# Two-layer sequence model on eight cores: packed words loaded and unpacked among the last tiles of x, zeros written one part per feature tile

## The chip, the cores and the metric

The kernel runs on the 8 cores of one Trainium2 chip. Each core takes one of the 8 batch rows (2048 tokens of 1024 features) through the whole model; the cores exchange nothing. The metric is the device time of the slowest core, in microseconds (us).

Engine names: PE multiplies matrices (PEld loads its weights), DVE is the vector engine, ACT the scalar engine, POOL the GpSimd engine, SP the engine that mostly issues DMAs. "SPq", "POOLq" and "ACTq" are the DMA issues of these engines.

## The reference

Four blocks follow each other, each added to its input and layer-normed: a gated scan, a ternary linear layer, an attention with relative positions, and a two-layer windowed attention with a gated feed-forward. The change touches the first two only:

```python
aiv = x @ W_aiv                       # 1024 -> 3 * 1024
a = sigmoid(a_proj + decay_bias);  i = sigmoid(i_proj)
s = sqrt(max(1 - a*a, 1e-8)) * (i * v)
h = chunked_scan(a, s)                # chunks of 64 tokens
x = layernorm(x + h @ W_mix + b_mix)
enc = (packed_weight[None, :] >> [0, 2, 4, 6]) & 3      # four quarters of the ternary weight
w = (enc - 1) * weight_scale
x = layernorm(x + quantised(x) @ w.T + bias)
```

The attention later needs a zeroed region in device memory (`sc_qre`); the first stage writes these zeros.

## The kernel before

The kernel is a row of stages. Each engine has its own written-out program in a stage, the engines meet at a barrier at its end, and semaphores order them in between. The order on an engine, and on the queue of DMAs that it issues, is the order of the code.

The first stage (`stage_scan`) begins with x. SP loads it as 16 tiles of 128 tokens (L122). PE transposes each tile in two halves (L170) into PSUM; ACT copies the first half to bf16 (L201), DVE the second (L308, "eviction" below, numbered 0 to 15). When all are copied, PE goes through 8 feature tiles j; for each it makes three products, called a(j), i(j) and v(j), of 32 matmuls each (L188). Two halves of PSUM, `pm` and `pb`, take them in turn, so i(j) must wait until DVE has used v(j-1) (semaphore `iv_out`, from L247). POOL loads the weights of tile j+2 when v(j) is done (L136, two buffers), and two tiles of W_mix with it (L154).

Per feature tile DVE runs `clip_decay` (L241), `run_decay` (a scan, L256), `signal` (L247 and L250) and `states` (L263 to L288), and ACT the sigmoids, roots, logarithms and exponentials. Between the last eviction and `clip_decay(0)` DVE has three pieces of work that belong to later stages or to the scan:

- `mask`: two memsets (L310, L312), read by the scans.
- unpacking: four instructions (L317), each of which takes one pair of bits out of the packed words `pk` into a buffer `tern`; POOL turns each into a quarter of the ternary weight `wq` (L141, "ternary" 0 to 3). There are two buffers, so unpack 2 waits for ternary 0 and unpack 3 for ternary 1.
- `bias_rows` (L295 to L302): b_mix split into three bf16 rows, nine short instructions after two memsets.

The packed words are 1 MB in 1 KB pieces and are issued by SP behind all 16 tiles of x; b_mix, copied to 128 partitions (0.5 MB), comes behind them. SP then waits for v(2) and issues the zeros:

```python
q.wait_ge(v_mm, 3)
for par in range(2):
    for r in range(4):
        q.dma_start(out=...sc_qre, in_=...c_zeros).then_inc(c.e_zero, 16)
```

These are 8 writes from device memory to device memory, 256 KB each in pieces of 512 bytes.

Of the kernel before, what the change touches and what calls it, by code (L numbers as in the profile page):

```python
# [9 lines left out]
I32 = mybir.dt.int32  # L10
# [3 lines left out]
D = 1024  # L14
T = 2048
# [49 lines left out]
def stage_scan(c):  # L65

    nc, dram = c.nc, c.dram
# [4 lines left out]
    pk_in = c.sem("pk_in")  # L72
    unp = c.sem("unp")
    wq_ok = c.sem("wq_ok")
# [6 lines left out]
    v_mm = c.sem("v_mm")  # L81
# [14 lines left out]
    with ExitStack() as es:  # L96
        mask = c.local(es, "mask", (128, T), BF16)
# [2 lines left out]
        G3 = c.local(es, "G3", (128, 32))  # L100
        wj = [c.R0[:, 3 * D * k:3 * D * (k + 1)] for k in range(2)]
        pk = c.HB[:, 6 * T:8 * T].bitcast(I32)
        tern = [c.HB[:, 2 * T + 2 * T * k:4 * T + 2 * T * k].bitcast(I32) for k in range(2)]

        rows = [c.X[:, T * k:T * (k + 1)] for k in range(8)] + [c.local(es, "row8", (128, T))[:]]
        A, B, C = (rows[n::3] for n in range(3))
# [1 line left out]
        def starts(buf, off=0):  # L108

            return buf.rearrange("p (c j) -> p c j", j=64)[:, :, off:off + 1]  # L110
# [5 lines left out]
        with nc.Block() as block:  # L116

            @block.sync
            def _(q):
                q.dma_start(out=c.identf[:], in_=dram["c_id_f32"]).then_inc(id_in, 16)  # L120
                for i in range(NTT):
                    q.dma_start(out=xt[i], in_=dram["x"][128 * i:128 * (i + 1), :]).then_inc(x_in[i], 16)  # L122
                q.dma_start(out=pk.rearrange("p (d r) -> p d r", d=8), in_=bass.AP(dram["pk"].tensor, 0, [[256, 128], [256 * 128, 8], [1, 256]])).then_inc(pk_in, 16)
                q.dma_start(out=c.bmB[:], in_=bass.AP(dram["b_mix"].tensor, 0, [[0, 128], [1, D]])).then_inc(c.bm_in, 16)
                q.wait_ge(v_mm, 3)
                for par in range(2):
                    for r in range(4):
                        q.dma_start(out=bass.AP(dram["sc_qre"].tensor, (par * T + 512 * r) * 384, [[384, 128], [384 * 128, 4], [1, 128]]),
                                    in_=bass.AP(dram["c_zeros"].tensor, 0, [[0, 128], [0, 4], [1, 128]])).then_inc(c.e_zero, 16)
                q.wait_ge(c.bm_in, 16)  # L130
                q.wait_ge(c.e_zero, 16 * 8)

            @block.gpsimd
            def _(q):
                def load(j):
                    q.dma_start(out=wj[j % 2], in_=bass.AP(dram["W_aiv"].tensor, j * 128 * 3 * D, [[3 * D, 128], [1, 3 * D]])).then_inc(wav_in[j % 2], 16)  # L136

                def ternary(s):

                    q.wait_ge(unp, s + 1)  # L140
                    q.tensor_scalar(out=c.wq[:].rearrange("p (d o) -> p d o", d=8)[:, :, 256 * s:256 * (s + 1)],  # L141
                                    in0=tern[s % 2].rearrange("p (d r) -> p d r", d=8), scalar1=-1.0, scalar2=None, op0=OP.add).then_inc(wq_ok)

                load(0)
                q.wait_ge(x_in[NTT - 4], 16)
                load(1)
                for s in range(4):
                    ternary(s)
                for j in range(NDT - 2):
                    q.wait_ge(v_mm, j + 1)  # L150
                    load(j + 2)
                    for d in (2 * j - 2, 2 * j - 1):
                        if 0 <= d < NDT:
                            q.dma_start(out=c.wm[d][:], in_=dram["W_mix"][128 * d:128 * (d + 1), :]).then_inc(c.wmix_in, 16)  # L154
# [83 lines left out]
            def _(q):  # L238
# [51 lines left out]
                def bias_rows():  # L290

                    f = c.bmB[0:96, :]
                    rest = [hb[0][0:96, 0:1024], hb[0][0:96, 1024:2048], hb[1][0:96, 0:1024]]
                    q.wait_ge(c.bm_in, 16)
                    q.memset(c.brow[:], 0.0)  # L295
                    q.memset(c.bone[:], 1.0)
                    for k in range(3):
                        q.tensor_copy(out=rest[k], in_=f)
                        q.drain()
                        q.tensor_copy(out=c.brow[32 * k:32 * k + 1, :], in_=rest[k][32 * k:32 * k + 1, :])  # L300
                        if k < 2:
                            q.tensor_tensor(out=f, in0=f, in1=rest[k], op=OP.subtract)  # L302
                            q.drain()

                for i in range(NTT):
                    bank = (2 * i + 1) % 4
                    q.wait_ge(x_tr, 2 * i + 2)
                    q.tensor_copy(out=wide(c.XB[:, 4 * T:8 * T])[:, :, 128 * i:128 * (i + 1)],  # L308
                                  in_=wide(pm[:, 512 * bank:512 * (bank + 1)], 128)).then_inc(xv_ev)
                q.memset(mask[:], 1.0)  # L310
                q.drain()
                q.memset(starts(mask[:]), 0.0)  # L312
                q.wait_ge(pk_in, 16)
                for s in range(4):
                    if s >= 2:
                        q.wait_ge(wq_ok, s - 1)
                    q.tensor_scalar(out=tern[s % 2], in0=pk, scalar1=2 * s, scalar2=3,  # L317
                                    op0=OP.logical_shift_right, op1=OP.bitwise_and).then_inc(unp)
                bias_rows()
                for j in range(NDT + 1):  # L320
                    if j < NDT:
# [13 lines left out]
def wide(ap2d, w=T):  # L335

    return ap2d.rearrange("p (d t) -> p d t", t=w)
# [1955 lines left out]
def build_program():  # L2293
# [3 lines left out]
    with es:  # L2297
# [111 lines left out]
        with ExitStack() as er:  # L2409
            c.R0 = c.local(er, "R0", (128, 4 * T), BF16)  # L2410
            with ExitStack() as ew:
                c.wm = [c.local(ew, f"wm{j}", (128, D), BF16) for j in range(NDT)]
                c.wq = c.local(ew, "wq", (128, NDT * D), BF16)
                c.bmB = c.local(ew, "bmB", (128, D))
                c.brow = c.local(ew, "brow", (96, D), BF16)
                c.bone = c.local(ew, "bone", (96, 128), BF16)
                stage_scan(c)
                stage_mid(c)
            c.end_of_block()
            c.R1 = c.local(er, "R1", (128, 2 * T), BF16)  # L2420
            stage_rel_attention(c)
            c.end_of_block()
            c.U = c.local(er, "u", (128, NDT * T), BF16)
            stage_rel_out(c)
            c.end_of_block()
            stage_layer(c, 0)
            c.end_of_block()
            stage_shift(c)
            stage_layer(c, 1)
# [56 lines left out]
```

## Time and profile before

| what | value |
|---|---|
| median of 3 timed runs | 3476.82 us |
| the three runs | 3302.26, 3476.82, 3552.93 us |
| profiled execution, its own time | 3277.8 us |
| its span, slowest cores 0 and 6 | 3276.2 us |
| spans of the other cores | 3257.2 to 3269.4 us |
| PE busy in the span | 2793.5 us, 85% |
| DVE, ACT, POOL busy | 47%, 46%, 19% |
| DMA | 321.50 MB, 98 GB/s on average |

The profile is of one execution and shows core 6 unless another core is named; times in it count from the start of its span. Its time is 1.6 us more than the span of the slowest core. The first stage takes the first 290 us of the span, about 9%.

### The profile page before, as it was taken

What the parts mean: (1) busy time and instruction counts of PE and PEld (TensorE: products, weight loads), DVE (VectorE), ACT (ScalarE), POOL (GpSimd) and SP (SyncE); (2) the same over time, 40 slices, a digit from 0 to 9 for tenths busy, and PEclk for the clock granted to TensorE, in tenths of its full rate; (3) what the DMA queues carried; (4) which work ended last, traced back from release to release, by engine and by line L of the source; (5) the groups of instructions that cost most, each with busy time, mean ns of one, the idle gap of its engine ahead of it and who ended that gap; (6) DMA issues with size and microseconds to landing.
All of it is one profiled execution on the core that took longest, in us unless ns stands there. A gap on an engine that the chain in (4) does not pass through costs nothing. (4 is left out here: it accounts for less than half of the span.)

```text
span 3276.2 us, 46128 instructions; the slowest of 8 cores (3257.2 to 3276.2 us)
## 1 busy us (share of the span) xinstructions
PE 2793.5 (85%) x14219; PEld 1255.5 (38%) x14219; DVE 1551.2 (47%) x2683; ACT 1520.8 (46%) x2023; POOL 620.5 (19%) x717
## 2 busy tenths in 40 slices
PE   6982969978888888947788879999978797899999
PEld 3431423334444444423233334444432343344443
DVE  4887853444555555546446751111136477211114
ACT  2873764247777777736336641110024476211104
POOL 3000220001111011104540122212037011532200
PEclk9996989979999999878895669999989756899999
DMA  5233372145666666549206662223030266433322
GB/s 152 49 55 119 65 169 101 53 121 160 170 167 165 169 163 175 145 100 245 56 15 101 121 121 40 39 39 52 1 65 1 51 124 122 80 83 75 57 38 103
DMA packets 446757, 321.50 MB, mean 98 GB/s; under 512 B 291377, under 2 KB 406858, under 8 KB 443674
## 3 DMA queue, kind: packets, MB, share of 16 engines
q1 hardware_dynamic: 393488, 210.37, 25.5%
q0 software_dynamic: 50272, 107.83, 17.8%
q8 instruction: 126, 2.06, 0.3%
q14 instruction: 109, 0.89, 0.1%
q10 hardware_dynamic: 2762, 0.34, 0.1%
HBM read 229.49 MB, written 86.57 MB: 96 GB/s over the span
## 5 line engine op out<-in xcount | busy, mean ns | idle before, releaser
L1143 ACT ACTIVATE xb<-pm 128x1024 bf16<-128x1024 f32 x512 | 504.9, 1022 | 99.3 <-PE pm L1003 60.7
L2002 ACT ACTIVATE l_Pb<-u,R 128x640 bf16<-128x640 f32 (+4 forms) x256 | 186.6, 755 | 133.1 <-DVE R L1926 86.3
L1926 DVE CUSTOM_DVE_ANT_0 u<-pm,l_cn 128x640 f32<-128x640 f32 (+4 forms) x256 | 186.7, 738 | 91.7 <-PE pm L1857 62.6
L1003 PE MATMUL pm<-R 65*128 65x512 bf16 (+3 forms) x640 | 188.8, 355 | 30.8 <-ACT Pn L1138 23.8
L2151 PE MATMUL pm<-xb,l_w1b 128*128 128x512 bf16 x648 | 168.0, 382 | 24.3 <-PEq L1809 24.3
L1001 PE MATMUL pm<-R 65*128 65x512 bf16 (+3 forms) x576 | 176.5, 368 | 10.8 <-ACT Pn L1138 7.5
L2158 PE MATMUL pb<-xb,l_w1b 128*128 128x512 bf16 x672 | 173.5, 381 | 0.0
L2158 PE MATMUL pb<-u,l_w1b 128*128 128x512 bf16 x672 | 172.5, 379 | 0.0
L2151 PE MATMUL pm<-u,l_w1b 128*128 128x512 bf16 x648 | 168.1, 382 | 0.0
L1857 PE MATMUL pm<-hb 64*128 64x512 bf16 (+3 forms) x448 | 151.3, 422 | 19.2 <-DVE R L1926 16.9
L2214 DVE SCALAR_TENSOR_TENSOR hb<-pb,l_b1c,hb 128x2048 bf16<-128x2048 f32 x16 | 37.6, 2351 | 183.4 <-PE pb L2158 183.4
L1877 PE MATMUL pb<-R,u 128*128 128x65 bf16 x1104 | 102.7, 235 | 24.8 <-DMA u<-l_Pb 24.7
L2200 ACT ACTIVATE hb<-pm,l_b1c 128x512 bf16<-128x512 f32 x64 | 38.7, 688 | 182.3 <-PE pm L2151 182.3
L1889 PE MATMUL pb<-R,xb 128*128 128x512 bf16 x256 | 110.6, 581 | 14.2 <-DMA xb<-u 5.2
L1028 PE MATMUL pb<-xb,VE 128*65 128x512 bf16 x384 | 119.0, 399 | 0.0
L1877 PEld LDWEIGHTS pb<-R,u 128*128 128x128 bf16 x1104 | 77.4, 124 | 108.4 <-issue 107.4
L1151 DVE COPY qst<-pb 128x512 f32<-128x512 f32 x128 | 87.7, 685 | 63.2 <-DMA sc_qre<-qst 50.1
L1026 PE MATMUL pb<-xb,VE 128*66 128x512 bf16 x384 | 112.4, 382 | 0.0
L1159 DVE TENSOR_TENSOR pm<-pm,X 128x960 f32<-128x960 f32 (+1 forms) x64 | 76.8, 1199 | 68.1 <-PE pm L984 67.8
L690 PE MATMUL pm<-xb,R 128*128 128x512 bf16 x384 | 96.6, 389 | 14.4 <-DMA selq<-c_selq 14.4
L1138 ACT ACTIVATE Pn<-pm 128x960 bf16<-128x960 f32 (+1 forms) x64 | 63.8, 997 | 85.4 <-DVE pm L1159 81.5
L2151 PEld LDWEIGHTS pm<-xb,l_w1b 128*128 128x128 bf16 x648 | 63.5, 98 | 101.8 <-issue 26.3
(358 smaller groups left out, 5469.0 us busy)
## 6 DMA issues: line engine op xcount, KB each, us to landing
sc_qre<-qst SPq DMA_DIRECT2D x128, 256.0 KB, 3.1
X<-sc_qre SPq DMA_DIRECT2D x64, 512.0 KB, 4.7
l_w1b<-l1f_w POOLq DMA_DIRECT2D x42, 512.0 KB, 5.2
X<-x SPq DMA_DIRECT2D x32, 512.0 KB, 17.2
sc_e<-Pn SPq DMA_DIRECT2D x64, 256.0 KB, 2.9
X<-sc_zi POOLq DMA_DIRECT2D x32, 512.0 KB, 6.3
Pr<-sc_e SPq DMA_DIRECT2D x64, 128.0 KB, 3.3
sc_y<-X POOLq DMA_DIRECT2D x16, 512.0 KB, 4.7
```

Of the source, the lines that this page charges most:

```text
L1001: m = q.matmul(o[:, 0:left], KR[h % 2][:, 128 * kt:128 * (kt + 1)], Qs[h % 2][:, q0:q0 + left], start=True, stop=True)
L1003: m = q.matmul(o[:, left:512], KL[h % 2][:, 128 * kt:128 * (kt + 1)], Qs[h % 2][:, q0 + left:q0 + 512], start=True, stop=True)
L1026: q.matmul(o, v66, a_tile(g, kt, 0, 512), start=first, stop=False)
L1028: q.matmul(o[0:65, :], v65, a_tile(g, kt, 0, 512), start=False, stop=False)
L1143: q.activation(out=a_tile(g, 2 * u, 0, 1024), in_=SB[n % 2], func=AF.Exp).then_inc(p_exp)
L1857: t = q.matmul(S[n % 2][:, lo:hi], lq, kk[r0:r0 + 64, 128 * ks[0] + lo:128 * ks[0] + hi], start=True, stop=True)
L1877: t = q.matmul(op[half % 2][:, 65 * (h % 4):65 * (h % 4) + 65], PT[n % NPT][:, 128 * i:128 * (i + 1)], V[kt][:, 65 * h:65 * h + 65], start ...
L1889: m = q.matmul(wp, XB[:, T * (4 + d) + 128 * t:T * (4 + d) + 128 * (t + 1)], wo[d][:, o:o + 512], start=(d == 0), stop=(d == 3))
L1926: q.tensor_tensor_reduce(out=sb[n % NSB][:, 0:w], in0=S[n % 2][:, 0:w], in1=cn[:, 640 - w:640], scale=1.0, scalar=1e30, op0=OP.add, op1=OP ...
L2002: q.activation(out=Pb[n % NPB][:, 0:w], in_=sb[n % NSB][:, 0:w], func=AF.Exp, scale=-1.0, bias=mn[:, n % 4:n % 4 + 1]).then_inc(p_exp)
L2151: t = q.matmul(pm[0:M, blk(nb)], w[:, d * M:(d + 1) * M], hsh[d][:, blk(nb)], start=(d == 0), stop=(d == 7))
L2158: t = q.matmul(pb[0:M, blk(nb)], w[:, (8 + d) * M:(9 + d) * M], hsh[d][:, blk(nb)], start=(d == 0), stop=(d == 7))
```

## The change

The packed words are issued behind the tenth tile of x, so ahead of the last six; b_mix is copied to 96 partitions instead of 128. A third buffer `tern` is taken from the part of `HB` that is free in this stage. The mask is set before the first eviction. Unpack 0, 1 and 2 stand behind evictions 13, 14 and 15, and unpack 3 at the end; unpack 3 waits for ternary 0. `bias_rows` writes where the third buffer lies, so DVE waits for ternary 2 ahead of it. The eight zero writes are issued one at a time, each when another v(j) is done.

```diff
-        tern = [c.HB[:, 2 * T + 2 * T * k:4 * T + 2 * T * k].bitcast(I32) for k in range(2)]
+        tern = [c.HB[:, 2 * T * k:2 * T * (k + 1)].bitcast(I32) for k in (1, 2, 0)]
...
                 for i in range(NTT):
                     q.dma_start(out=xt[i], in_=dram["x"][128 * i:128 * (i + 1), :]).then_inc(x_in[i], 16)
-                q.dma_start(out=pk.rearrange("p (d r) -> p d r", d=8), ...).then_inc(pk_in, 16)
-                q.dma_start(out=c.bmB[:], in_=bass.AP(dram["b_mix"].tensor, 0, [[0, 128], [1, D]])).then_inc(c.bm_in, 16)
-                q.wait_ge(v_mm, 3)
+                    if i == 9:
+                        q.dma_start(out=pk.rearrange("p (d r) -> p d r", d=8), ...).then_inc(pk_in, 16)
+                q.dma_start(out=c.bmB[0:96, :], in_=bass.AP(dram["b_mix"].tensor, 0, [[0, 96], [1, D]])).then_inc(c.bm_in, 16)
                 for par in range(2):
                     for r in range(4):
+                        q.wait_ge(v_mm, 4 * par + r + 1)
                         q.dma_start(out=bass.AP(dram["sc_qre"].tensor, ...
...
-                                    in0=tern[s % 2].rearrange("p (d r) -> p d r", d=8), ...).then_inc(wq_ok)
+                                    in0=tern[s % 3].rearrange("p (d r) -> p d r", d=8), ...).then_inc(wq_ok)
...
+                def unpack(s):
+                    if s == 0:
+                        q.wait_ge(pk_in, 16)
+                    if s >= 3:
+                        q.wait_ge(wq_ok, s - 2)
+                    q.tensor_scalar(out=tern[s % 3], in0=pk, ...).then_inc(unp)
+
+                q.memset(mask[:], 1.0)
+                q.drain()
+                q.memset(starts(mask[:]), 0.0)
                 for i in range(NTT):
                     ...
-                q.memset(mask[:], 1.0)
-                q.drain()
-                q.memset(starts(mask[:]), 0.0)
-                q.wait_ge(pk_in, 16)
-                for s in range(4):
-                    if s >= 2:
-                        q.wait_ge(wq_ok, s - 1)
-                    q.tensor_scalar(out=tern[s % 2], in0=pk, ...).then_inc(unp)
+                    if i >= 13:
+                        unpack(i - 13)
+                unpack(3)
+                q.wait_ge(wq_ok, 3)
                 bias_rows()
```

On DVE, from the evictions to the start of `bias_rows`, this stood before (the CAST is the eviction, `hb<-hb` the unpacking out of `pk`, both of which lie in `HB`; `x_tr` is PE's transpose, `wq_ok` POOL's ternary):

```order
L308 CAST xb<-pm 128x4x128 [waits x_tr] x16
L310 MEMSET mask 128x2048
L312 MEMSET mask 128x32
L317 TENSOR_SCALAR hb<-hb 128x2048 [waits pk_in]
L317 TENSOR_SCALAR hb<-hb 128x2048
L317 TENSOR_SCALAR hb<-hb 128x2048 [waits wq_ok] x2
L295 MEMSET brow 96x1024 [waits bm_in]
```

and this stands there now:

```order
L314 MEMSET mask 128x2048
L316 MEMSET mask 128x32
L320 CAST xb<-pm 128x4x128 [waits x_tr] x14
L311 TENSOR_SCALAR hb<-hb 128x2048 [waits pk_in]
L320 CAST xb<-pm 128x4x128 [waits x_tr]
L311 TENSOR_SCALAR hb<-hb 128x2048
L320 CAST xb<-pm 128x4x128 [waits x_tr]
L311 TENSOR_SCALAR hb<-hb 128x2048
L311 TENSOR_SCALAR hb<-hb 128x2048 [waits wq_ok]
L296 MEMSET brow 96x1024 [waits wq_ok,bm_in]
```

The memsets moved to the front, the last two evictions now stand behind an unpacking each, and one wait for POOL moved from unpack 2 to the first memset of `bias_rows`.

On SP's queue of the first stage, this stood before:

```order
L122 DMA X<-x 128x1024 x16
L123 DMA hb<-pk 128x8x256
L124 DMA bmB<-b_mix 128x1024
L128 DMA sc_qre<-c_zeros 128x4x128 [waits v_mm]
L128 DMA sc_qre<-c_zeros 128x4x128 x7
```

and this stands there now:

```order
L122 DMA X<-x 128x1024 x10
L124 DMA hb<-pk 128x8x256
L122 DMA X<-x 128x1024 x6
L125 DMA bmB<-b_mix 96x1024
L129 DMA sc_qre<-c_zeros 128x4x128 [waits v_mm] x8
```

The packed words moved ahead of six tiles of x, and each zero write has a wait of its own.

## Rows read from the trace of the kernel before

**Rows 1.** Busy time by stretch, core 6: stretch, its length, PE, PEld, DVE, ACT, POOL, clock, DMA, GB/s.

```profile
145.21:169.09 23.88, 21.38 (x91) 9.03 (x89) 22.85 (x17) 19.84 (x17) 1.86 (x2) 0.93 0.18 32
169.09:196.12 27.03, 15.10 (x61) 6.44 (x62) 22.95 (x17) 14.61 (x11) 2.01 (x3) 0.75 0.71 106
196.12:223.37 27.25, 27.25 (x128) 12.38 (x127) 22.98 (x16) 25.21 (x23) 0.54 (x1) 1.00 0.27 54
```

**Rows 2.** Timeline, next stage's first matmul: start, length, operation, [idle before <- releaser].

```profile
290.03 0.58 PE L448 MATMUL pm<-brow,bone 96*128 96x512 bf16 x1 [44.01 <-PEq L116]
```

**Rows 3.** Timeline of DVE around the end of x, merged where alike.

```profile
41.82 0.69 DVE L308 CAST xb<-pm 128x512 bf16<-128x512 f32 x1 [4.81 <-PE pm L170]
...
48.12 0.69 DVE L308 CAST xb<-pm 128x512 bf16<-128x512 f32 x1 [3.90 <-PE pm L170]
...
51.13 1.23 DVE L317 TENSOR_SCALAR hb<-hb 128x2048 int32<-128x2048 int32 x1 [0.18 <-issue]
...
52.28 1.22 DVE L317 TENSOR_SCALAR hb<-hb 128x2048 int32<-128x2048 int32 x1
...
58.83 6.32 DVE L317 TENSOR_SCALAR hb<-hb 128x2048 int32<-128x2048 int32 x1 [5.33 <-POOL wq L141]
...
67.42 4.63 DVE L298 CAST hb<-bmB 96x1024 bf16<-96x1024 f32 x1
72.12 5.42 DVE L300 COPY brow<-hb 1x1024 bf16<-1x1024 bf16 x1
...
82.84 1.23 DVE L241 TENSOR_SCALAR X<-X 128x2048 f32<-128x2048 f32 x1
```

**Rows 4.** Timeline of POOL, the four ternaries (one row holds two).

```profile
52.55 11.52 POOL L141 TENSOR_SCALAR wq<-hb 128x2048 bf16<-128x2048 int32 x2 [16.55 <-DVE hb L317]
...
58.72 5.35 POOL L141 TENSOR_SCALAR wq<-hb 128x2048 bf16<-128x2048 int32 x1
65.31 6.20 POOL L141 TENSOR_SCALAR wq<-hb 128x2048 bf16<-128x2048 int32 x1 [1.24 <-DVE hb L317]
...
65.31 11.95 POOL L141 TENSOR_SCALAR wq<-hb 128x2048 bf16<-128x2048 int32 x2 [1.24 <-DVE hb L317]
```

**Rows 5.** Timeline of PE: i(1) and a(5), the two long waits of the stage.

```profile
86.41 8.67 PE L188 MATMUL pm<-xb,R 128*128 128x512 bf16 x32 [8.04 <-DVE X L247]
...
181.02 9.15 PE L188 MATMUL pb<-xb,R 128*128 128x512 bf16 x32 [12.09 <-DMA R<-W_aiv]
```

**Rows 6.** Timeline of PE: transposes of tiles 7, 12 and 15 of x, then a(0).

```profile
26.09 1.06 PE L170 MATMUL pm<-identf,X 128*128 128x128 f32 x8 [0.56 <-DMA X<-x]
...
35.15 1.06 PE L170 MATMUL pm<-identf,X 128*128 128x128 f32 x8 [0.87 <-DMA X<-x]
...
46.08 1.94 PE L170 MATMUL pm<-identf,X 128*128 128x128 f32 x8 [2.66 <-DMA X<-x]
...
49.10 8.55 PE L188 MATMUL pm<-xb,R 128*128 128x512 bf16 x32 [1.09 <-DVE xb L308]
```

**Rows 7.** The packed words: issue on SP's queue, and the DMA's time to landing (last number).

```profile
19.59 3.96 SPq L123 DMA_DIRECT2D hb<-pk  x1
...
hb<-pk SPq DMA_DIRECT2D x1, 1024.0 KB, 29.0
```

**Rows 8.** Landing times of the weight loads L136 issued at 102.54, 123.26 and 144.57 us.

```profile
DMA to landing us min/median/max: 8.8/8.8/8.8
...
DMA to landing us min/median/max: 18.0/18.0/18.0
...
DMA to landing us min/median/max: 36.2/36.2/36.2
```

**Rows 9.** The zero writes: their issue on SP's queue, and the landing time of the first.

```profile
122.80 40.51 SPq L128 DMA_DIRECT2D sc_qre<-c_zeros  x8
...
DMA to landing us min/median/max: 14.1/14.1/14.1
```

**Rows 10.** Busy time by stretch, core 2, columns as in rows 1.

```profile
145.21:169.09 23.88, 19.19 (x86) 8.28 (x86) 22.85 (x17) 19.84 (x17) 2.55 (x4) 1.00 0.99 32
```

More of the change, by code:

```diff
@@ L122, in _ @@
                     q.dma_start(out=xt[i], in_=dram["x"][128 * i:128 * (i + 1), :]).then_inc(x_in[i], 16)
-                q.dma_start(out=pk.rearrange("p (d r) -> p d r", d=8), in_=bass.AP(dram["pk"].tensor, 0, [[256, 128], [256 * 128, 8], [1, 256]])).then_inc(pk_in, 16)
-                q.dma_start(out=c.bmB[:], in_=bass.AP(dram["b_mix"].tensor, 0, [[0, 128], [1, D]])).then_inc(c.bm_in, 16)
-                q.wait_ge(v_mm, 3)
+                    if i == 9:
+                        q.dma_start(out=pk.rearrange("p (d r) -> p d r", d=8), in_=bass.AP(dram["pk"].tensor, 0, [[256, 128], [256 * 128, 8], [1, 256]])).then_inc(pk_in, 16)
+                q.dma_start(out=c.bmB[0:96, :], in_=bass.AP(dram["b_mix"].tensor, 0, [[0, 96], [1, D]])).then_inc(c.bm_in, 16)
                 for par in range(2):
                     for r in range(4):
+                        q.wait_ge(v_mm, 4 * par + r + 1)
                         q.dma_start(out=bass.AP(dram["sc_qre"].tensor, (par * T + 512 * r) * 384, [[384, 128], [384 * 128, 4], [1, 128]]),
@@ L141, in ternary @@
                     q.tensor_scalar(out=c.wq[:].rearrange("p (d o) -> p d o", d=8)[:, :, 256 * s:256 * (s + 1)],
-                                    in0=tern[s % 2].rearrange("p (d r) -> p d r", d=8), scalar1=-1.0, scalar2=None, op0=OP.add).then_inc(wq_ok)
+                                    in0=tern[s % 3].rearrange("p (d r) -> p d r", d=8), scalar1=-1.0, scalar2=None, op0=OP.add).then_inc(wq_ok)
                 load(0)
@@ L303, in bias_rows @@
                             q.drain()
+                def unpack(s):
[3 more added lines that the diff above has]
+                        q.wait_ge(wq_ok, s - 2)
+                    q.tensor_scalar(out=tern[s % 3], in0=pk, scalar1=2 * s, scalar2=3,
+                                    op0=OP.logical_shift_right, op1=OP.bitwise_and).then_inc(unp)
+                q.memset(mask[:], 1.0)
+                q.drain()
+                q.memset(starts(mask[:]), 0.0)
                 for i in range(NTT):
@@ L309, in _ @@
                                   in_=wide(pm[:, 512 * bank:512 * (bank + 1)], 128)).then_inc(xv_ev)
-                q.memset(mask[:], 1.0)
-                q.drain()
-                q.memset(starts(mask[:]), 0.0)
-                q.wait_ge(pk_in, 16)
-                for s in range(4):
-                    if s >= 2:
-                        q.wait_ge(wq_ok, s - 1)
-                    q.tensor_scalar(out=tern[s % 2], in0=pk, scalar1=2 * s, scalar2=3,
-                                    op0=OP.logical_shift_right, op1=OP.bitwise_and).then_inc(unp)
+                    if i >= 13:
+                        unpack(i - 13)
+                unpack(3)
+                q.wait_ge(wq_ok, 3)
                 bias_rows()
```

## The prediction

> **What bounds the kernel now.** I read the busy time by stretch first, then the timeline of the first stage, engine by engine. The stage ends with DVE: PE's next work comes 44.01 us after its last, released by the barrier [rows 2], and in between DVE works off the last feature tiles. In the middle of the stage DVE is busy 22.85 of the 23.88 us that a feature tile takes, PE 21.38 [rows 1]. So DVE's pace, 23.88 us per feature tile, bounds the stage, and a wait of PE counts only where it later starves DVE. There are two such places.
>
> The first is the start. DVE reaches `clip_decay(0)` only at 82.84, 34.0 us after its last eviction ended at 48.81 [rows 3]. PE is through with a(1) at 78.37 and waits 8.04 us for DVE before i(1), which then runs 8.67 us [rows 5]; 32 matmuls at the full granted clock, 1.00, take 27.25 / 4 = 6.8 [rows 1]. The second is a(5), where PE waits 12.09 us for weights [rows 5]. That load, issued at 144.57, landed after 36.2 us; the load before it took 18.0, and the one before the zeros began took 8.8 [rows 8]. The two feature tiles around this wait take 27.03 and 27.25 us, where DVE is busy no longer than in the one before (22.95 and 22.98), and the first of them has a granted clock of 0.75 of 2.4 GHz [rows 1].
>
> The first stage is 290 of 3276 us. What is won or lost there moves all that follows by the same amount, as a barrier ends it.
>
> **The change, part by part.** The sum is made against the profiled execution's own 3277.8 us (span 3276.2 of core 6, and 1.6 around it).
>
> *Packed words ahead of six tiles of x.* Five tiles, from tile 7 to tile 12, take 35.15 - 26.09 = 9.06 us [rows 6], 1.81 per 0.5 MB; 1 MB ahead of tile 13 so costs 3.6 us. The lower end is 0: the DMA engines might fill gaps. At the upper end tile 13 lands only when the packed words landed before, at 19.59 + 29.0 = 48.6 [rows 7]. I take 3.6, since the queue takes its transfers in order.
>
> *Mask ahead of x.* It costs nothing: DVE idles 4.81 us before a single eviction [rows 3], and before the first one no tile is there.
>
> *Unpacking among the evictions.* Eviction 13 began at 41.82 [rows 3]. With 3.6 on it, 0.69 for itself and 0.2 to issue, unpack 0 starts at 46.3 instead of 51.13. The packed words are there: they are queued three tiles ahead of tile 13. What follows depends on whether DVE and POOL work side by side. Before, unpack 1 began at 52.28, 0.27 us before POOL's ternary, and took 1.22. Unpack 2 began at 58.83, 0.11 us after POOL's next one had begun at 58.72, and took 6.32, to 1.08 us after that one's end at 64.07 [rows 3, 4]. The CAST at 67.42 and the COPY at 72.12 were held in the same way, 4.63 and 5.42 us [rows 3]. In the new order eviction 14 stands between unpack 0 and unpack 1, so unpack 1 begins about 0.7 us after POOL has: I take the 6.32 as its pattern, not the 1.22. The Trainium skill (SBUF — State Buffer, "Who interferes with whom") says that the shared port pair of VectorE and GpSimd belongs to whichever starts first, for its whole instruction. It speaks against placing an unpacking behind an eviction; the two rows of unpack 1 and unpack 2 agree with it.
>
> Counted from unpack 0 by [rows 3, 4]: POOL starts at +1.42 and takes 6.17, to 7.59. Unpack 1 ends 1.08 later, at 8.67; ternary 1 runs from 8.83 (0.16 later, as after unpack 2 before) for 5.35, to 14.18. Eviction 15 follows unpack 1 and ends at 9.4. Unpack 2 is held to 15.26, unpack 3 slips in behind it, ternary 2 runs from 15.42 to 21.62 (6.20), ternary 3 to 27.37 (5.75). `bias_rows` waits for ternary 2, its memsets pass, its first CAST is held until 0.54 after ternary 3 (before: 71.51 and 72.05), its first COPY takes 0.5 (no longer held, a guess from the short copies), and the rest of `bias_rows` lasts as before, from the end of the COPY at 77.54 to 82.84, 5.30. `clip_decay(0)` so begins at +33.7. Before it was 82.84 - 51.13 = +31.7: the work between is 2.0 us longer and starts 4.8 earlier. It begins at 80.0, **2.8 us earlier**. Without any holding POOL's four would run on without a gap (+24.9 for the last) and `clip_decay(0)` would stand at +31.2.
>
> PE starts later, and this must stay hidden. a(0) began 0.98 after the start of eviction 15 [rows 3, 6]; now that is 46.3 + 8.7 + 1.0 = 56.0 instead of 49.10. It then runs 29.27 us to the end of a(1), at 85.3. DVE has given back the buffer by then, 3.57 us after the start of `clip_decay(0)` [rows 3, 5], at 83.6. So PE's wait of 8.04 is gone, i(1) begins 1.1 us earlier than before and, with no wait ahead of it, takes some 6.9 instead of 8.67: it ends 2.9 earlier. Both paths agree on 2.8. Of the two PE's own is now the later by 1.7 us, so a further delay of eviction 15 would cost its full length.
>
> Ends: with no delay of x and no holding, 42.7 + 31.2 = 73.9, a gain of 8.9. With tile 13 landing at 48.6, then 2.04 for transposes and 0.9 as above, unpack 0 is at 51.5 and `clip_decay(0)` at 85.2, a loss of 2.4.
>
> *b_mix on 96 partitions* takes a quarter of 0.5 MB away, 0.5 us of transfer behind everything that is waited for: nothing.
>
> *Zeros one by one.* Before, eight writes stood in the queue from 122.80 on, their issue alone lasted 40.51 us, and the first landed after 14.1 [rows 9]. While they ran, core 2's DMA engines were 99% busy and moved 32 GB/s [rows 10], 0.76 MB in 23.88 us: one write of 256 KB is worth some 8 us of all engines. Now one write is issued with each load and its two tiles of W_mix. A load then takes 8.8 + 8 = 17 us as an estimate, close to the 18.0 of the load that began with the first zeros [rows 8]. It is needed one feature tile later, 21 us at PE's pace and 23.88 at DVE's. So none of the loads is waited for, and both long periods come back to 23.88: 27.03 + 27.25 - 47.76 = **6.5 us**. The ends: 0 if the load to a(5) is as late as before, 6.5 if not; I keep 6.5. SP now ends its stage only after the eighth write, issued with the last v, some 44 us ahead of the barrier [rows 2]; three times the 14.1 us has room there.
>
> Sum: 3277.8 - 2.8 - 6.5 = **3268.5 us**, 0.3% less. Added ends: 3277.8 - 8.9 - 6.5 = 3262 and 3277.8 + 2.4 = 3280.
>
> **The rivals.**
>
> *Slower: every load meets a zero write.* Loads 2 and 3 had none beside them, now six loads have. If one write in flight already holds a load for longer than 23.88 us, each of the six delays DVE as the one at a(5) did, 6.5 us: 39 - 6.5 - 2.8 gives 3277.8 + 30 = 3307. For it: 36.2 us for one load, and engines 99% busy at 32 GB/s. Against: 18.0 for a load with several writes queued. The Trainium skill (DMA: Bandwidth & Descriptors, "Queues, rings and completion order") says that each DMA engine takes turns between its queues, packet by packet; by that a load is held only as long as the one write lasts, as I forecast, and the 36.2 us, behind a deep queue of zeros, do not follow from it.
>
> *The packed words land late.* If they come after tile 13, unpack 0 waits with two evictions behind it on DVE, and PE behind these: the gain at the start shrinks to nothing, 3271. Against: three tiles of x lie between.
>
> *The zeros are not the cause at a(5).* Then only 2.8 is won, 3275. Against: the load without zeros, 8.8 us.
>
> *No holding at the start.* 3262, if POOL and DVE run side by side; the 6.32 speaks against it.
>
> **How the numbers follow.** Forecast 0.60, packed words late 0.14, zeros not the cause 0.08, no holding 0.08, slower by the loads 0.05, other things 0.05. All named cases lie within 2% of before, and 2% (65 us) is about what a measurement of this kernel can tell from no change. Faster by over 2% 0.03, within 0.93, slower 0.04, both outer ones from what the trace doesn't show. The cases alone give 3255 to 3310. But the time of the unchanged kernel lies between 3302 and 3553 in the three timed runs, the profiled 3277.8 is below all of them, and their median, 3476.82, is 6% above it; nothing in this trace tells which of these the new time will be taken like. The sum holds against an execution like the profiled one; the range reaches up to the median, 3255 to 3480.
>
> **What would show it.** Right: `clip_decay(0)` near 80 on core 6, a(0) near 56, unpack 1 and unpack 2 of 5 to 6 us, no wait of PE before i(1), loads of 12 to 20 us, no wait at a(5), periods of 23.9 throughout. Wrong: an unpack 0 released by the packed words, loads over 24 us, or PE waiting for weights at several feature tiles. The whole would be wrong if a later stage changed by more than these 9 us.

## The result, and the profile after

Against the kernel before, run in turn on the same chip, the ratio of the times is 0.9948, interval 0.9924 to 0.9973: 0.5% faster, on average 3271.9 us after and 3288.9 before. The median of all 22 runs is 3277.91 us after and 3313.30 before. In some executions of either kernel the cores of one die run at a lower clock and take longer; ratios and averages here leave those out, the medians don't.

Two later comparisons of the same two kernels (below) gave 0.9954 (0.9921 to 0.9987) and 0.9977 (0.9958 to 0.9996). The forecast was 9.3 us of 3277.8, a ratio of 0.9972.

The profiled execution after took 3274.96 us, its span 3273.4. The first stage tells more than the whole. This is the timeline of PE on core 6 after: start, length, operation, idle time before it. It answers to [rows 2, 5, 6].

```profile
44.52 1.06 PE L171 MATMUL pm<-identf,X 128*128 128x128 f32 x8 [0.37 <-ACT xb L202]
52.84 9.19 PE L189 MATMUL pm<-xb,R 128*128 128x512 bf16 x31 [7.26 <-DVE xb L320]
...
75.68 7.07 PE L189 MATMUL pb<-xb,R 128*128 128x512 bf16 x31
82.59 7.07 PE L189 MATMUL pm<-xb,R 128*128 128x512 bf16 x31
...
277.99 0.58 PE L455 MATMUL pm<-brow,bone 96*128 96x512 bf16 x1 [44.01 <-PEq L116]
```

PE now waits 7.26 us at the start for the last eviction: a(0) begins at 52.84 instead of 49.10, i(1) (the row at 82.59) follows a(1) without a wait instead of after 8.04 us, and the next stage begins at 277.99 instead of 290.03. On the six cores 0 to 3, 6 and 7 it begins between 277.7 and 278.9; before, on the eight cores, between 283.9 and 293.2, median 288.7.

DVE and POOL on core 6 after, the part that answers to [rows 3, 4] (a row with x2 holds two, and its length runs from the first start to the last end):

```profile
43.11 0.69 DVE L320 CAST xb<-pm 128x512 bf16<-128x512 f32 x1 [0.65 <-PE pm L171]
43.71 1.22 DVE L311 TENSOR_SCALAR hb<-hb 128x2048 int32<-128x2048 int32 x1
44.84 0.69 DVE L320 CAST xb<-pm 128x512 bf16<-128x512 f32 x1
45.45 6.13 DVE L311 TENSOR_SCALAR hb<-hb 128x2048 int32<-128x2048 int32 x1
51.50 0.67 DVE L320 CAST xb<-pm 128x512 bf16<-128x512 f32 x1
52.10 7.21 DVE L311 TENSOR_SCALAR hb<-hb 128x2048 int32<-128x2048 int32 x2
64.94 0.91 DVE L296 MEMSET brow<- 96x1024 bf16 x1 [5.63 <-POOL wq L142]
65.91 4.50 DVE L299 CAST hb<-bmB 96x1024 bf16<-96x1024 f32 x1
...
76.20 1.23 DVE L242 TENSOR_SCALAR X<-X 128x2048 f32<-128x2048 f32 x1
```

```profile
45.13 5.37 POOL L142 TENSOR_SCALAR wq<-hb 128x2048 bf16<-128x2048 int32 x1 [3.78 <-DVE hb L311]
51.74 5.36 POOL L142 TENSOR_SCALAR wq<-hb 128x2048 bf16<-128x2048 int32 x1 [1.24 <-DVE hb L311]
58.34 11.53 POOL L142 TENSOR_SCALAR wq<-hb 128x2048 bf16<-128x2048 int32 x2 [1.24 <-DVE hb L311]
```

Unpack 1 began at 45.45, 0.32 us after POOL's ternary, and lasted until 1.08 us after that one's end at 50.50. The last eviction stood behind it. PE had finished its last transpose at 45.58, and so waited 7.26 us. The evictions themselves are not held: the one at 51.50 took 0.67.

The middle of the stage on core 6 after, busy time by stretch with the columns of [rows 1]; below it the landing times of the loads issued at 76.4, 97.1, 117.8 and 186.9 us, as in [rows 8], and of the eight zero writes (shortest, median, longest), as in [rows 9]:

```profile
139.79:163.67 23.88, 20.98 (x96) 9.31 (x97) 22.85 (x18) 19.84 (x17) 2.55 (x4) 1.00 0.39 67
163.67:187.50 23.83, 20.89 (x96) 9.19 (x96) 22.87 (x17) 19.85 (x17) 2.39 (x3) 1.00 0.37 67
187.50:211.33 23.83, 20.93 (x96) 9.26 (x97) 22.87 (x18) 19.85 (x17) 0.00 (x0) 1.00 0.25 45
```

```profile
DMA to landing us min/median/max: 15.4/15.4/15.4
...
DMA to landing us min/median/max: 14.0/14.0/14.0
...
DMA to landing us min/median/max: 15.1/15.1/15.1
...
DMA to landing us min/median/max: 15.0/15.0/15.0
...
DMA to landing us min/median/max: 8.9/10.7/11.3
```

On core 6 none of the three feature tiles shown takes longer than 23.88 us any more; the two that took 27.03 and 27.25 take 23.83 each. On all eight cores the loads issued from v(0) on land within 19 us; the longest before took 32 to 40, core by core.

Two cores went another way in this execution. Core 5, busy time by stretch, and its next stage's start:

```profile
125.00:150.00 25.00, 25.00 (x97) 10.38 (x96) 22.77 (x17) 19.68 (x17) 1.60 (x3) 0.81 0.39 63
...
293.25 0.59 PE L455 MATMUL pm<-brow,bone 96*128 96x512 bf16 x1 [41.21 <-PEq L116]
```

On cores 4 and 5 the granted clock was 0.81 of 2.4 GHz from about 65 to about 225 us, between its two levels of 0.5 and 1.0 (1.2 and 2.4 GHz). PE was busy all that time and became the bound, with 25.2 us per feature tile, and the stage ended at 292.5 and 293.3. Core 5 then was the slowest core. Whether the edit does this is asked below.

### The profile page after: what moved, and what is told of

Its sections match the earlier page's. It is cut to its first block and busy times, and to the rows that moved or that the text cites. A ratio compares the mean times of both kernels' runs of the same rounds, so it can differ in the third digit from the quotient of the medians.

```text
span 3273.4 us, 46135 instructions; the slowest of 8 cores (3248.1 to 3273.4 us)
## 1 busy us (share of the span) xinstructions
PE 2807.5 (86%) x14219; PEld 1259.8 (38%) x14219; DVE 1550.6 (47%) x2683; ACT 1524.2 (47%) x2023; POOL 618.0 (19%) x717
## 5 line engine op out<-in xcount | busy, mean ns | idle before, releaser
L1933 DVE CUSTOM_DVE_ANT_0 u<-pm,l_cn 128x640 f32<-128x640 f32 (+4 forms) x256 | 186.7, 738 | 88.3 <-PE pm L1864 53.8
L1008 PE MATMUL pm<-R 65*128 65x512 bf16 (+3 forms) x576 | 175.8, 367 | 10.8 <-ACT Pn L1145 7.5
L697 PE MATMUL pm<-xb,R 128*128 128x512 bf16 x384 | 96.3, 389 | 14.6 <-DMA selq<-c_selq 14.6
L189 PE MATMUL pm<-xb,R 128*128 128x512 bf16 x384 | 100.4, 428 | 7.7 <-DVE xb L320 7.7
```

Source lines behind the costliest of these rows:

```text
L1008: m = q.matmul(o[:, 0:left], KR[h % 2][:, 128 * kt:128 * (kt + 1)], Qs[h % 2][:, q0:q0 + left], start=True, stop=True)
L1933: q.tensor_tensor_reduce(out=sb[n % NSB][:, 0:w], in0=S[n % 2][:, 0:w], in1=cn[:, 640 - w:640], scale=1.0, scalar=1e30, op0=OP.add, op1=OP ...
```

## The experiments

In the order of their questions. "Stage end" is the start of the next stage's first matmul, on the eight cores of the one profile; before it has a median of 288.7 us, after 278.1 on the six cores at full clock. The changed kernel was profiled three times in all, with medians of 278.1, 277.9 and 281.5: differences of up to 3.6 us are met between executions of one and the same kernel.

**Zeros one by one, nothing else.** On the kernel before:

```diff
-                q.wait_ge(v_mm, 3)
                 for par in range(2):
                     for r in range(4):
+                        q.wait_ge(v_mm, 4 * par + r + 1)
```

> The kernel before with one edit, the zero writes issued one per feature tile. Two gains (my theory): the start is untouched, so clip_decay(0) stays at 78 to 83 us and PE still waits some 8 us before i(1); every weight load lands in 14 to 18 us, PE waits for none, the feature tiles 5 to 7 take 23.9 us each, and the stage ends 4 to 10 us earlier than before's 284 to 293 us, median 288.7, so near 282. Rival (the start brings all of it): the stage ends where it did, near 288. Rival (one zero write beside every load is dear): several waits for weights, stage end over 295.

Measured: ratio 0.9967 (0.9950 to 0.9984). Stage end 279.5 to 283.0, median 280.7: 8.0 earlier. On core 6, PE's long waits:

```profile
83.57 8.64 PE L188 MATMUL pm<-xb,R 128*128 128x512 bf16 x31 [13.71 <-DVE X L247]
150.39 8.75 PE L188 MATMUL pb<-xb,R 128*128 128x512 bf16 x32 [2.33 <-DVE X L247]
...
280.50 0.58 PE L448 MATMUL pm<-brow,bone 96*128 96x512 bf16 x1 [44.00 <-PEq L116]
```

The wait before i(1) is there, 13.71 us here; the one for weights is gone on every core, and the tiles 5 to 7 take 23.8 each on every core. The zeros' part of the change brings its gain without the rest.

**The start, with the zeros as before.** On the changed kernel:

```diff
+                q.wait_ge(v_mm, 3)
                 for par in range(2):
                     for r in range(4):
-                        q.wait_ge(v_mm, 4 * par + r + 1)
```

> The changed kernel with the zero writes put back to eight at once after v(2). Two gains: start as in the changed kernel (a(0) near 53, clip_decay(0) near 76, clip_decay(1) near 89), then the wait for weights at a(5) of 9 to 16 us is back and the stage ends 4 to 10 us later than the changed kernel's 278, near 285. Rival (the zeros are not the cause): no wait at a(5), stage end 278.

Measured: ratio 0.9989 (0.9962 to 1.0015), so the time by itself does not tell this version from the kernel before. Stage end 279.3 to 290.3, median 286.0: 2.7 earlier than before. Core 6:

```profile
52.94 8.31 PE L189 MATMUL pm<-xb,R 128*128 128x512 bf16 x31 [7.30 <-DVE xb L320]
...
172.55 8.43 PE L189 MATMUL pb<-xb,R 128*128 128x512 bf16 x31 [9.83 <-DMA R<-W_aiv]
```

The wait for weights is back on all eight cores, 8 to 14.5 us. 8.0 and 2.7 make 10.7, and the change as a whole moves the stage end by 10.6: the two parts add up, though an agreement to 0.1 us is luck where profiles of one kernel differ by 3.6. The parts of the start (words, mask, order of the unpacking, b_mix) were not all run one by one; the words and the order are below.

**Where the zeros may stand.** Two per feature tile for the first four, and all eight behind v(0), both on the changed kernel:

```diff
-                        q.wait_ge(v_mm, 4 * par + r + 1)
+                        q.wait_ge(v_mm, (4 * par + r) // 2 + 1)
```

> The changed kernel with two zero writes behind each of the first four v instead of one behind each of the eight. If a load is held for as long as the zero writes issued with it last (8 us each): four of the loads land in 20 to 26 us, PE waits for some of them for up to 3 us, and the stage ends within 3 us of 278. If a queue of two already holds a load as the deep queue did (32 to 40 us): several waits of 8 us or more and a stage end over 290.

Measured: 3273.27 us, one run. Stage end 277.1 to 284.2, median 280.7. The longest load lands after 20 to 25 us, core by core; on cores 0 and 2 PE waits 4.76 and 4.07 us for one, on core 6 under 2 us twice. Two writes at a time are at the edge.

```diff
+                q.wait_ge(v_mm, 1)
                 for par in range(2):
                     for r in range(4):
-                        q.wait_ge(v_mm, 4 * par + r + 1)
```

> The changed kernel with all eight zero writes issued behind v(0). If the deep queue is what holds a load: the same three loads in a row as before the change, now two tiles earlier: 18, 32 to 40 and 25 us, one long wait of PE for weights, at a(3) instead of a(5), and a stage end 3 to 10 us behind 278. If it was something else that only happens at a(5) (the loads of W_mix, other traffic): no wait at a(3).

Measured: 3288.59 us, one run. Stage end 288.0 to 300.5, median 294.1, 16 later than the changed kernel, more than expected. Core 0, PE's wait, and the landing times of the loads issued behind v(0), v(1) and v(2):

```profile
144.06 8.82 PE L189 MATMUL pb<-xb,R 128*128 128x512 bf16 x31 [24.55 <-DMA R<-W_aiv]
```

```profile
DMA to landing us min/median/max: 15.1/15.1/15.1
...
DMA to landing us min/median/max: 44.5/44.5/44.5
...
DMA to landing us min/median/max: 35.0/35.0/35.0
```

The same sequence as [rows 8] (18.0, then 36.2), two feature tiles earlier and worse. So neither a(5) nor W_mix is special. On cores 0, 1, 3, 5 and 7 the load that is issued together with the zeros still gets through in 14 to 18 us, and the next two, issued while many are queued, take 30 to 45 and 23 to 35; PE waits at a(3). On cores 2, 4 and 6 already the first takes about 25, the next two 29 to 31 and 36 to 38; PE waits 5 us at a(2), 3 to 4 at a(3) and 12 to 15 at a(4), which was not expected.

**Unpack 1 and 2 behind the last eviction.** On the changed kernel:

```diff
-                    if i >= 13:
-                        unpack(i - 13)
-                unpack(3)
+                    if i == 13:
+                        unpack(0)
+                for s in range(1, 4):
+                    unpack(s)
```

> The changed kernel with unpack 1 and 2 moved behind the last eviction, unpack 0 still behind eviction 13. If the held unpack 1 is what delays a(0): a(0) starts 7 to 8 us earlier, near 46, unpack 1 is still held 5 to 6 us, clip_decay(0) comes 1 us earlier (75), PE is ahead and waits some 5 us before i(1) again. If DVE's chain bounds the start the stage ends within 2 us of 278; if PE's late a(0) bounds it (clip_decay(1) stood 12.4 us behind clip_decay(0) in the changed kernel, 10.3 before), clip_decay(1) and the stage end come 2 to 3 us earlier, near 275.5.

Measured: ratio 0.9968 (0.9951 to 0.9984). Stage end 276.4 to 282.7, median 278.6: no gain on the changed kernel. a(0) began at 48.5 in the median, 5 us earlier (7 to 8 were expected), `clip_decay(0)` at 77.8, not near 75. Core 6:

```profile
52.78 6.85 PE L189 MATMUL pm<-xb,R 128*128 128x512 bf16 x31 [1.88 <-DVE xb L320]
85.61 8.60 PE L189 MATMUL pm<-xb,R 128*128 128x512 bf16 x31 [5.25 <-DVE X L248]
```

PE now waits only 1.88 us for the last eviction, as x came late on this core; on core 3 a(0) began at 46.0. But it waits 4.6 to 5.3 us before i(1) on all cores. What was won at a(0) is given back there: DVE's chain from unpack 0 to `clip_decay(0)` is next in line. On cores 0 and 1 some loads took 23.6 and 25.6 us and PE waited 2 to 3 us for them, so one zero write per load can leave little to spare; why the loads were slower on these two cores was not traced.

**And `bias_rows` behind `signal(0)`.** The last edit, and:

```diff
-                q.wait_ge(wq_ok, 3)
-                bias_rows()
                 for j in range(NDT + 1):
+                    if j == 1:
+                        q.wait_ge(wq_ok, 3)
+                        bias_rows()
```

> The same as the one before, and bias_rows moved behind signal(0), into the idle time of DVE ahead of clip_decay(1). If what remains at the start is DVE's chain: clip_decay(0) at 69 to 72 (right behind the last ternary), clip_decay(1) near 82, stage end near 271, 7 us under the changed kernel. If PE's order bounds it, no more than 2 us under the one before.

Measured: ratio 0.9949 (0.9920 to 0.9979), in the same comparison as the one before; the two intervals overlap. Stage end 269.4 to 274.8, median 272.1, as expected. The profiled execution took 3430.64 us, but in this stage the granted clock was 0.97 to 1.00 from 90 to 150 us, and 0.81 later on cores 0 and 1 alone. Core 4, DVE:

```profile
62.30 6.37 DVE L242 TENSOR_SCALAR X<-X 128x2048 f32<-128x2048 f32 x1
75.61 0.91 DVE L296 MEMSET brow<- 96x1024 bf16 x1 [0.16 <-issue]
...
83.46 1.23 DVE L242 TENSOR_SCALAR X<-X 128x2048 f32<-128x2048 f32 x1 [0.89 <-ACT X L225]
```

`clip_decay(0)` began at 58.5 to 64.3 on the eight cores, not at 69 to 72: it does not wait for the last ternary, but now is itself the instruction that POOL holds, 6.37 instead of 1.23 us, and ends at 68.7 on core 4. `clip_decay(1)`, the last row, comes at 80 to 85 on the eight cores instead of 88 to 90, and DVE idles only 0.89 us before it.

**Packed words last again**, on the changed kernel (`if i == 9` becomes `if i == NTT - 1`).

> The changed kernel with the packed words issued behind all tiles of x again. If the early words are what lets the unpacking stand among the evictions: unpack 0 waits for them until 46 to 50 us with evictions 14 and 15 behind it, a(0) starts at 55 to 60 us, clip_decay(0) comes at 79 to 83 us, and the stage ends 3 to 6 us behind the changed kernel's 278. If they are hidden anyway: no change.

Measured: 3273.14 us in the profiled execution, the shortest of three runs. Stage end 279.8 to 285.4, median 281.7, 3.6 later than the changed kernel's first profile, but about as late as its third (281.5), where x came late; here x came early (eviction 13 at 39.7 in the median). a(0) at 55.2 to 60.2, `clip_decay(0)` at 78.7 to 84.0. Core 6, DVE:

```profile
46.20 1.23 DVE L311 TENSOR_SCALAR hb<-hb 128x2048 int32<-128x2048 int32 x1 [8.51 <-DMA hb<-pk]
```

Unpack 0 waits 8.51 us for the words with two evictions behind it, on the eight cores 6.8 to 8.5, and PE waits 11.7 to 15.9 us for the last eviction, where it was 6.5 to 8.1 in the changed kernel. So the new order needs the early words; what they are worth at the stage end is not clear of the scatter between executions.

**The changed kernel again**, twice, the second time beside the version with `bias_rows` moved.

> The changed kernel once more. If the granted clock of 0.81 on cores 4 and 5 in its first profile came with that execution and not with the edit: 1.00 on all cores from 90 to 150 us, the stage ends at 277 to 280 us on all eight, the ratio to the kernel before is again 0.993 to 0.997. If the edit brings it: again one or two cores at 0.8, stage end over 290 there.

Measured: ratio 0.9954 (0.9921 to 0.9987); granted clock 0.97 to 1.00 on all cores from 90 to 150 us, stage end 275.8 to 280.2, median 277.9. The 0.81 did not come back.

> The changed kernel beside it: stage end 276 to 280 us, ratio to the kernel before 0.995 to 0.996.

Measured: ratio 0.9977 (0.9958 to 0.9996), a smaller gain than expected. Stage end 278.3 to 283.9, median 281.5, later than expected too: a(0) began at 53.8 to 58.4, as x had come later (eviction 13 at 46.9 in the median, 44.3 in the first profile). Clock 0.99 to 1.00 from 90 to 150 us.

> The version with unpack 1 and 2 behind the last eviction and bias_rows behind signal(0), once more, beside the changed kernel on the same chip. If its earlier end of the first stage (269 to 275 us) reaches the end of the kernel: a ratio to the kernel before 0.002 under that of the changed kernel, 0.992 to 0.994; the stage ends at 269 to 275 again. If the later stages take it back: the same ratio as the changed kernel.

Measured: ratio 0.9944 (0.9916 to 0.9973), averages 3264.8 and, for the changed kernel beside it, 3274.7. The intervals overlap. Stage end 267.8 to 274.2 on cores 2 to 7; on cores 0 and 1, at a granted clock of 0.81 in this execution, 287.3 and 281.1. So the 0.81 is met in another kernel and on other cores too, and two of three profiles of the changed kernel do not have it: nothing points to the edit as its cause. What brings it is not shown.

## Why the prediction was right or wrong

*The holding, the core of the argument, was right.* Unpack 1 took 6.13 us (forecast: the 6.32 of unpack 2 before), unpack 2 likewise 6.08, a(0) was put off and the cost stayed hidden behind the wait that it replaced. The chain from unpack 0 to `clip_decay(0)` was forecast at 33.7 and is 76.20 - 43.71 = 32.5, since two of POOL's four instructions are shorter: ternary 0 takes 5.37 where I put 6.17, ternary 3 5.36 where I put 5.75. The words ahead of six tiles of x cost more than the 3.6 us put: on core 6 eviction 13 came only 1.3 us later than before, but the median of the eight cores moved from 39.6 to 44.3, by 4.7, and with the words issued last again it is 39.7. Core 6, which I read, was the exception before: its last eviction ended at 48.8, on the others at 40.3 to 45.6. On the seven others unpack 0 had waited 2.0 to 4.0 us for the packed words, which landed at 46.7 to 50.0; only on core 6 did it stand behind the late eviction and the mask. So most cores won by the earlier words, and `clip_decay(0)` came 2.5 earlier in the median (forecast 2.8), not 6.6 as on core 6.

*PE as the next in line was right.* `clip_decay(0)` came 6.6 us earlier on core 6, but `clip_decay(1)`, 12.4 us behind it instead of 10.3, only 4.5: i(1) no longer waits for DVE, it waits for its turn on PE. The version with unpack 1 and 2 moved shows the other side, 4.6 to 5.3 us of waiting for DVE. Start and PE are balanced within these few us, and only shortening both, as in the version with `bias_rows` moved, brings more. Over eight cores the start is worth 2.7 at the stage end (forecast 2.8); so close a match is luck, by the scatter between executions.

*The zeros: the mechanism was right, and the size about right.* 6.5 was read from core 6, and core 6 gave just that; the eight cores had lost 3.1 to 10.3 in these two tiles, 6.6 in the median, by the reckoning of the forecast. The experiment with the zeros alone moves the median stage end by 8.0; part of that is that its `clip_decay(2)` came 0.8 earlier, ahead of these tiles. The loads take 14 to 19 us where I put 17. The rival in which every load is held was refuted; two writes per load, though, already cost some cores a wait. The rival that the zeros are not the cause was refuted twice: their return brings the wait back, and their move to v(0) moves it.

*The step that failed is the first term of the sum, 3277.8 us, as the time before.* It was the time of one execution, and the terms were read on one of its cores; the prediction says itself that nothing in the trace tells whether the new times would be taken like it. The range was then stretched to 3480 because the three runs shown had a median of 3476.82. The runs showed other times before in its place: an average of 3288.9 in the first comparison and 3279.1 to 3283.4 in the three others, and medians of 3313.30, 3279.97, 3285.93 and 3300.75. Taken at its word, 3268.5 against 3476.82 would be 6% and against 3313.30 1.4%, where the measured change is 0.5%; only read against the profile's own time is it a forecast of 0.28%, and it then lies at the edge of the first interval and inside the two later ones. That 3268.5 comes so close to the measured average of 3271.9 is luck: the base was 11 us too low there and the gain, 9.3 instead of 17.0, about 8 too small. The range of the sum, 3255 to 3310, holds all medians of the changed kernel (3277.91, 3279.12, 3279.59).

*What stays open.* The three comparisons give 8 to 17 us. The stage end explains 10.6 in the first profile after and 10.8 in the second, and 7.2 in the third, where x came later. The later stages are not where the rest lies, as far as the profiles show: from the stage end to the end of the span a core takes 2980.2 us before and 2979.7, 2977.8 and 2980.8 after, in the median of the eight. But single cores take 2959 to 2994, and the metric takes the slowest of them. The rest, up to 6 us in the first comparison, where the kernel before itself averaged 3289 instead of 3279 to 3283, was not traced. Less scatter in the stage end (9.4 us before; after, 1.2 on the six cores at full clock, and 4.4 and 5.6 on all eight in the later profiles) may count beyond its mean; no run separates this.

## What to carry to other kernels

Transfers that nobody waits for can still hold those that are waited for: here it paid to issue them one at a time, each beside a load that has a whole tile's time, and not as a block. An instruction of DVE that GpSimd's work can hold (6.13 instead of 1.22 us here) must not stand ahead of something short that another engine waits for, unless that engine's wait is hidden. And before a second bottleneck is called solved, see which engine is next: here, one edit at the start brought nothing by itself (278.6 against 278.1), and together with a second one 6 us (272.1). The second was not run alone.

## What was not expected of the hardware

Loads issued while the eight writes of small pieces from device memory to device memory were queued took up to 40 us before the change, and up to 44.5 with all eight behind v(0), where the two loads ahead of the first write had taken 6.5 to 9.0. Before, this was so with the DMA engines' busy share at 0.18 on core 6 and 0.99 on core 2 over the same stretch [rows 1, 10]: the busy share alone does not show that a load is held.

The granted clock stood at 0.81 on two neighbouring cores at a time, while the means of the other cores were 0.96 to 1.00 over the same stretch: on 4 and 5 once, for some 160 us, and on 0 and 1 twice, for some 160 and some 80 us, these two in executions that took 3462.04 and 3430.64 us in all. On core 5 it is 0.81 in every stretch of 2 us between 100 and 184 us, with PE busy throughout. 32 matmuls then followed each other every 8.4 us instead of 6.9.
